# Gated attention and feed-forward block: full-word product parts replaced by half-word parts

**Profile.** One profiled execution on the slowest core, in us unless ns is written; L12 is line 12 of the kernel. 1 busy time (PEld: TensorE's weight loads), 2 busy tenths in 40 slices (PEclk: granted clock), 3 DMA queues, 4 the chain that ended last, 5 costly groups with the idle time before them and its releaser, 6 DMA issues. The chain is left out here.

```text
span 1455.0 us, 19963 instructions
## 1 busy us (share of the span) xinstructions
PE 1411.8 (97%) x6702; PEld 866.9 (60%) x6702; DVE 1138.2 (78%) x1927; ACT 1103.9 (76%) x2007; POOL 510.0 (35%) x654
## 2 busy tenths in 40 slices
PE   4899999999999999999999999999999999999994
PEld 4555666565666656666665666656666665666652
DVE  7976887868778696877869788696877869688685
ACT  4677787778878777887777778777878777778765
POOL 1121433324343342434324243332433324243333
PEclk9999999999999999999999999999999999999997
DMA  4001011010100111020010100101020010101001
GB/s 132 1 1 44 16 41 47 23 51 30 59 15 23 51 37 52 15 69 20 22 52 29 58 16 22 59 30 51 22 66 15 23 51 30 58 15 45 15 23 65
DMA packets 32164, 54.31 MB, mean 37 GB/s; under 512 B 6319, under 2 KB 6842, under 8 KB 32062
## 3 DMA queue, kind: packets, MB, share of 16 engines
q1 hardware_dynamic: 27630, 51.69, 10.6%
q10 hardware_dynamic: 4432, 1.34, 0.4%
HBM read 36.24 MB, written 16.78 MB: 36 GB/s over the span
## 5 line engine op out<-in xcount | busy, mean ns | idle before, releaser
L350 PE MATMUL ring<-x,w_gu 128*128 128x512 f16 x2816 | 744.7, 382 | 4.7 <-DVE ring L1350 3.9
L894 ACT ACTIVATE ring<-ring,ratio 128x512 f32<-128x512 f32 x528 | 348.8, 666 | 199.0 <-PE ring L350 194.9
L1350 DVE TENSOR_SCALAR ring<-ring,ratio 128x512 f32<-128x512 f32 x528 | 393.7, 754 | 91.4 <-PE ring L350 84.0
L350 PEld LDWEIGHTS ring<-x,w_gu 128*128 128x128 f16 x2816 | 217.2, 98 | 329.3 <-issue 119.8
L1714 POOL CAST h_hi<-h 128x512 fp32r<-128x512 f32 x176 | 114.5, 650 | 802.7 <-DVE h L1371 802.7
L375 PE MATMUL y<-h_hi,wd 128*128 128x512 f32 x704 | 365.6, 519 | 3.1 <-POOL h_lo L1716 3.1
L916 ACT ACTIVATE y<-y,ratio_d 128x512 f32<-128x512 f32 x480 | 303.8, 663 | 7.1 <-PE y L376 5.4
L376 PE MATMUL y<-h_lo,wd 128*128 128x512 f32 x704 | 278.5, 396 | 0.0
L1716 POOL TENSOR_TENSOR h_lo<-h,h_hi 128x512 fp32r<-128x512 f32 x176 | 225.8, 1283 | 14.1
L375 PEld LDWEIGHTS y<-h_hi,wd 128*128 128x128 f32 x704 | 133.6, 190 | 69.1 <-POOL h_lo L1716 3.7
L1359 DVE SCALAR_TENSOR_TENSOR th<-th,ring 128x512 f32<-128x512 f32 x176 | 119.9, 681 | 47.0 <-ACT th L905 47.0
(11 more groups left out here) (132 smaller groups left out, 1692.7 us busy)
## 6 DMA issues: line engine op xcount, KB each, us to landing
fin<-in_L_attn_x_dram SPq DMA_DIRECT2D x64, 256.0 KB, 2.9
out_dram<-fin SPq DMA_DIRECT2D x64, 256.0 KB, 2.1
xn<-in_L_attn_x_dram SPq DMA_DIRECT2D x15, 1024.0 KB, 5.7
xn<-in_L_attn_x_dram SPq DMA_DIRECT2D x4, 256.0 KB, 5.6
att<-in_L_attn_Wo_dram SPq DMA_DIRECT2D x1, 1024.0 KB, 9.4
fin<-_ffn_gate_up_packed_dram ACTq DMA_DIRECT2D x2, 352.0 KB, 5.0
fin<-n_L_ffn_down_packed_dram ACTq DMA_DIRECT2D x1, 352.0 KB, 10.4
bias<-in_L_attn_bo_dram SPq DMA_DIRECT2D x1, 256.0 KB, 9.9
```

Of the source, the lines that this page charges most:

```text
L350: last = nc.tensor.matmul(bank[:, :], w_gu[:, k, o:o + P], x16[:, parity, part, k, :], start=(k == 0 and part == 0), stop=(part == 1), ski ...
L894: nc.scalar.activation(bank[:, :], bank[:, :], ACT.Copy, scale=ratio[:, G % STEPS, k:k + 1])\
L1350: nc.vector.tensor_scalar(bank[:, :], bank[:, :], ratio[:, n, k:k + 1], None, ALU.mult)\
```

**Timings so far.**

| what | before |
|---|---|
| time, median of 3 | 1456.99 us |
| time of the profiled execution | 1456.77 us |
| its span | 1455.0 us |
| TensorE busy | 1411.8 us (97%) |
| VectorE busy | 1138.2 us (78%) |
| ScalarE busy | 1103.9 us (76%) |
| GpSimd busy | 510.0 us (35%) |
| half-word gate and up products, 128 x 512 | 2816 |
| full-word down products, 128 x 512 | 2 x 704 |
| full-word V products, 128 x 512 | 3 x 256 |
| full-word G products, 128 x 512 | 3 x 160 |
| full-word SA products in the batches, 128 x 512 | 3 x 60, and 3 x 4 ahead of them |
| load of Wo, from issue to landing | 9.4 us |

**Reference program.**

```python
    state  = einsum('blh,hr->blr', x, Ws)          # H = 512, rank 64
    action = einsum('blh,hr->blr', x, Wa)
    q = einsum('bir,bjr->bij', state, action) / 8  # causal, 512 x 512
    out = einsum('bij,bjh->bih', softmax(q), x)
    s = einsum('bih,ho->bio', out, Wo.T) + bo
...
    gate_up = einsum('bsh,oh->bso', x, w_gu)
    gate, up = (gate_up[..., :I], gate_up[..., I:])    # I = 1408
    h = silu(gate) * up
    y = einsum('bsi,hi->bsh', h, w_down)
    y = y / sqrt(mean(y * y) + 1e-6)
...
x = x + s * silu(y)        # around both, on xn = layernorm(x)
```

**Patch.** The parts of down, SA, V and G become fp16. The normed x, already kept as two fp16 parts for gate and up (times 1024), serves SA and V too; its full-word copies and ScalarE's eight copies a batch that made them go. As fp16 has a smaller range, factors are worked out on the chip at the start: from the sum of squares of Wo and of Ws and Wa (ScalarE squares, TensorE adds over the partitions, GpSimd takes the power -0.5), and from the largest product of scales (VectorE's maximum, a transpose, a second maximum, a product that spreads it). They are folded into scales that were applied already; r2s, one number per token, is one more small operation of GpSimd for each tile of tokens. The state and action products with each other (E) and all transposes stay in full words. The lists of calls of all engines are made anew, in another order of the same calls.

```diff
-        wd = sb("wd", [P, STEPS, HID], F32R)
-        wo_hi = sb("wo_hi", [P, KT, HID], F32R)
-        wsa_hi = sb("wsa_hi", [P, KT, 2 * RANK], F32R)
+        wd = sb("wd", [P, STEPS, HID], F16)
+        wo_hi = sb("wo_hi", [P, KT, HID], F16)
+        wsa_hi = sb("wsa_hi", [P, KT, 2 * RANK], F16)
...
-        xt_hi = sb("xt_hi", [P, KT, SEQ], F32R)
-        xt_lo = sb("xt_lo", [P, KT, SEQ], F32R)
-        v_hi = sb("v_hi", [P, TT, HID], F32R)
+        v_hi = sb("v_hi", [P, TT, HID], F16)
-        pt_hi = sb("pt_hi", [P, SEQ], F32R)
+        pt_hi = sb("pt_hi", [P, SEQ], F16)
-        h_hi = sb("h_hi", [P, 3, SEQ], F32R)
+        h_hi = sb("h_hi", [P, 3, SEQ], F16)
...
+            pe.wait_ge(square_done, 2)
+            nc.tensor.matmul(aux[:, 0:2], ones[:, :], w_square[:, :], start=True, stop=True).then_inc(sum_done, 1)
             for t in range(TT):
                 pe.wait_ge(xn_done, t + 1)
...
+            pe.wait_ge(w_sum_done, 1)
+            pe.wait_ge(s_link, 2)
+            nc.tensor.transpose(aux[0:1, 0:P], s_max[:, :], ident[:, :]).then_inc(s_turned, 1)
+            pe.wait_ge(s_top_done, 1)
+            nc.tensor.matmul(aux[:, 0:1], ones[0:1, :], s_top[:, :], start=True, stop=True).then_inc(s_spread, 1)
             fill("X", 0)
+            pe.wait_ge(s_link, 3)
             fill("X", 1)
...
-            def state_action(k):
-                pairs = ((wsa_hi, xt_hi), (wsa_hi, xt_lo), (wsa_lo, xt_hi))
-                return [(w[:, k, :], v[:, k, :]) for w, v in pairs]
+            def state_action(par, k):
+                return [(w[:, k, :], x16[:, par, part, k, :]) for w, part in ((wsa_hi, 0), (wsa_hi, 1), (wsa_lo, 0))]
...
-                                pairs = ((xt_hi, wo_hi), (xt_lo, wo_hi), (xt_hi, wo_lo))
-                                products += [(v[:, k, tt], w[:, k, :]) for v, w in pairs]
+                                products += [(x16[:, par, part, k, tt], w[:, k, :])
+                                             for part, w in ((0, wo_hi), (1, wo_hi), (0, wo_lo))]
...
-            def xt_parts(B, par, k):
-
-                act.wait_ge(xthi_done, 4 * B + k + 1)
-                nc.scalar.activation(xt_hi[:, k, :], x16[:, par, 0, k, :], ACT.Copy, scale=1.0 / XSCALE)\
-                    .then_inc(xtback_done, 1)
-                act.wait_ge(xtlo_done, 4 * B + k + 1)
-                nc.scalar.activation(x16[:, par, 1, k, :], xt_lo[:, k, :].bitcast(F32), ACT.Copy, scale=XSCALE)\
-                    .then_inc(x16lo_done, 1)
...
+            act.wait_ge(d_wsa, 32)
+            nc.scalar.activation(v_lo[:, 0, :], prob[:, 0, :], ACT.Square, accum_out=w_square[:, 1:2])\
+                .then_inc(square_done, 1)
+            act.wait_ge(d_wo, 16)
+            nc.scalar.activation(v_hi[:, :, :], att[:, :, :], ACT.Square, accum_out=w_square[:, 0:1])\
+                .then_inc(square_done, 1)
             for k in range(KT):
                 xt_high(0, 0, k, x0_bank[k])
...
-                nc.vector.scalar_tensor_tensor(xt_lo[:, k, :], x16[:, par, 0, k, :], -1.0 / XSCALE, bank[:, :],
-                                               ALU.mult, ALU.add).then_inc(xtlo_done, 1)
+                nc.vector.scalar_tensor_tensor(x16[:, par, 1, k, :], bank[:, :], XSCALE, x16[:, par, 0, k, :],
+                                               ALU.mult, ALU.subtract).then_inc(xtlo_done, 1)
...
             for t in range(TT):
                 norm(0, t)
+            dve.wait_ge(sum_done, 1)
+            nc.vector.tensor_scalar(w_sum[:, :], aux[:, 0:2], W_NORM, TINY, ALU.mult, ALU.add).then_inc(w_sum_done, 1)
...
             keep_words()
+            dve.wait_ge(s_turned, 1)
+            nc.vector.reduce_max(s_top[:, :], aux[0:1, 0:P], AX.X).then_inc(s_top_done, 1)
             chunk_values(0)
...
-                        nc.vector.tensor_tensor(v_lo[:, n, :], aux[:, :], v_hi[:, n, :].bitcast(F32), ALU.subtract)\
-                            .then_inc(vlo_done, 1)
+                        nc.vector.scalar_tensor_tensor(v_lo[:, n, :], aux[:, :], V_SCALE, v_hi[:, n, :], ALU.mult,
+                                                       ALU.subtract).then_inc(vlo_done, 1)
...
-                    nc.gpsimd.tensor_tensor(h_lo[:, s, :], h32[:, G % 2, :], h_hi[:, s, :].bitcast(F32),
+                    nc.gpsimd.tensor_tensor(h_lo[:, s, :], h32[:, G % 2, :], h_hi[:, s, :],
                                             ALU.subtract).then_inc(hlo_done, 1)
...
+                    nc.gpsimd.tensor_tensor(r2s[:, t:t + 1], r2[:, t:t + 1], unscale[:, 0:1], ALU.mult)\
+                        .then_inc(r2s_done, 1)
```

More of the change, by code:

```diff
@@ L36, in gated_attention_ffn @@
     XSCALE = 1024.0
+    W_NORM = 2.0 ** -30
+    V_SCALE = 2.0 ** -14
+    H_BOUND = 2.0 ** 8
+    P_LOG = 14.0 * math.log(2.0)
+    TINY = 1e-30
     VALUE = 16384.0
@@ L79, in gated_attention_ffn @@
         const = sb("const", [P, 4, TT], F32)
+        ones = sb("ones", [P, P], F32)
+        w_square = sb("w_square", [P, 2], F32)
+        w_sum = sb("w_sum", [P, 2], F32)
+        w_scale = sb("w_scale", [P, 2], F32)
+        unscale = sb("unscale", [P, 1], F32)
+        q_scale = sb("q_scale", [P, 1], F32)
+        q_minus = sb("q_minus", [P, 1], F32)
+        s_square = sb("s_square", [P, 2 * STEPS, KT], F32)
+        s_max = sb("s_max", [P, 1], F32)
+        s_top = sb("s_top", [1, 1], F32)
+        s_bound = sb("s_bound", [P, 1], F32)
+        h_scale = sb("h_scale", [P, 1], F32)
+        sc_y = sb("sc_y", [P, KT], F32)
+        r2s = sb("r2s", [P, TT], F32)
         CONSTS = (-0.5, LN_EPS, 4.0 / HID, 4.0 * RMS_EPS)
         xn = sb("xn", [P, TT, HID], F32)
-        xt_hi = sb("xt_hi", [P, KT, SEQ], F32R)
-        xt_lo = sb("xt_lo", [P, KT, SEQ], F32R)
         x16 = sb("x16", [P, 2, 2, KT, SEQ], F16)
@@ L135, in gated_attention_ffn @@
         raw_d = x16_1[0:STEPS, 2 * INNER:2 * INNER + HID]
-        wsa32 = prob[:, 0, :].rearrange("p (k r) -> p k r", k=KT)
+        wsa32, wsa_scaled = (prob[:, n, :].rearrange("p (k r) -> p k r", k=KT) for n in range(2))
         d_wsa, d_scales, d_gu, d_wo, d_down, d_bo = (
@@ L144, in gated_attention_ffn @@
         scale_fill, scale_done = sem("scale_fill"), sem("scale_done")
+        square_done, sum_done, w_sum_done, w_scale_done, attn_scale = (
+            sem(n) for n in ("square_done", "sum_done", "w_sum_done", "w_scale_done", "attn_scale"))
+        s_link, s_turned, s_top_done, s_spread = (sem(n) for n in ("s_link", "s_turned", "s_top_done", "s_spread"))
         wsa_split, wsa_done = sem("wsa_split"), sem("wsa_done")
@@ L167, in gated_attention_ffn @@
                              "ptlo_done", "rinv_done", "att_done"))
[L168 to L171, removed]
+        xthi_done, xtlo_done = sem("xthi_done"), sem("xtlo_done")
+        sq_done, msq_done, r2_done, r2s_done, ytanh_done, fa_done, fb_done, add_done = (
+            sem(n) for n in ("sq_done", "msq_done", "r2_done", "r2s_done", "ytanh_done", "fa_done", "fb_done", "add_done"))
         xr_loaded = [sem(f"xr_loaded{n}") for n in range(2)]
@@ L308, in _ @@
             for k in range(KT):
-                pe.wait_ge(xtback_done, k + 1)
-                for n, (w, v) in enumerate(state_action(k)):
+                for n, (w, v) in enumerate(state_action(0, k)):
                     last = nc.tensor.matmul(ring[2][:, :], w, v, start=(k == 0 and n == 0), stop=(k == KT - 1 and n == 2))
@@ L426, in aux_half @@
                             for k in range(KT):
-                                products += state_action(k)
+                                products += state_action(1 - par, k)
                         elif kind == "V":
@@ L508, in iteration @@
                     gate(1, 3)
-                    aux_half(4, 0)
+                    aux_half(3, 0)
                     gate(2, 0)
+                    aux_half(3, 1)
                     up(1, 1)
                     gate(2, 1)
+                    fill("W", 2)
+                    up(2, 0)
+                    gate(2, 2)
+                    aux_half(4, 0)
+                    down(0, 0)
                     up(1, 2)
-                    gate(2, 2)
-                    up(2, 0)
+                    gate(2, 3)
@@ L539, in iteration @@
                     aux_half(8, 0)
+                    gate(4, 1)
+                    up(3, 2)
+                    up(4, 0)
                     down(1, 3)
-                    gate(4, 0)
-                    up(3, 2)
+                    gate(4, 2)
                     aux_half(9, 0)
-                    down(2, 0)
-                    gate(4, 1)
+                    up(4, 1)
+                    gate(4, 3)
+                    up(3, 3)
                     aux_half(10, 0)
                     aux_half(10, 1)
-                    up(3, 3)
@@ L592, in iteration @@
+                    down(4, 3)
                     down(5, 0)
+                    up(7, 0)
                     down(5, 1)
-                    up(6, 2)
+                    aux_half(19, 0)
+                    gate(8, 0)
```

(150 more changed lines are left out.)

643 lines of the change are left out of this document (306 added, 337 removed).

**Estimate beforehand.** The prediction took TensorE's product slots to bound the kernel: 1457 us, less 64 saved on TensorE, plus 4 for the longer start and 5 for waits, gives 1402 us, with 1388 to 1424 us 8 times in 10.

**Outcome.** The kernel now needs 1.8% less time.

The changed kernel takes 1431.8 us, the median of 4 runs (1428.73 to 1433.43), beside 1457.32 us of the kernel before: a ratio of 0.9823, 95% interval 0.9804 to 0.9842. It is 25.5 us faster; the forecast was 55 us. The profiled execution took 1430.45 us, its span is 1428.7 us.

What follows compares the result with a forecast made beforehand.

Steps and rivals of the forecast that it cites:

- the products' slot: On TensorE: 2,848 full-word products become half-word ones, each slot about 0.018 us shorter, saving 51 us.
- The borders between kinds: On TensorE: changes between full-word and half-word products cost about 0.02 us each; some 45 in each of 16 batches go, 13 us.
- waits of the tighter schedule: Across engines: less slack adds 5 us of waits, which the anew made call order should hold low.
- 83% of a batch: On VectorE: its work of about 69.5 us would be 83% of a batch shortened from about 87 to about 83.5 us.
- The start: TensorE's first transposes come after Wo's sum of squares; VectorE waits there and for the turned maximum: 4 us given back.
- The way to the other side: Quicker TensorE catches up with rescaling on VectorE and ScalarE; waits eat all 64 us: 1461 us; slower by over 0.2%: 0.06.

**Why the prediction was right in direction and wrong in size.**

**The gain is the products' slot, as forecast.** The kernel took 1431.8 instead of 1457.3 us, 25.5 us less, where 55 us less had been forecast. The forecast said that 2,848 full-word products would each come about 0.018 us nearer to the next. Measured: 0.233 us became 0.216 us, and the slots of a batch went from 85.6 to 82.6 us, 3.03 us, or 48 us in 16 batches, where 51 us had been set down. With the half-word parts alone, in the old order of calls, the kernel took 1429.79 us against 1431.8 us with the new order, so the parts made the gain and the order added nothing. What within a full-word product takes the 17 ns was not tested. Its weight load takes 190 ns instead of 98 ns in the profile, but that overlaps the product before.

**The borders between kinds were priced too high.** The forecast took 0.02 us off for each of 45 borders a batch, 13 us, from a half-word slot of 0.214 us that no row showed. The slot is 0.216 us. Without the two longest waits of a batch before and the five longest after (below), 0.8 us stood over the slots and 0.6 us do now: 0.2 us, or some 4 us in 16 batches. TensorE's saving without waits is thus some 52 us, not 64.

**The waits were the step that failed.** For waits of the tighter schedule 5 us were added, with the trust that the new order would hold them low. Five waits in each batch hold 1.86 us, where the kernel before had two of 0.31 us together. That is 1.55 us more, about 23 us in 15 batches, and the largest part of the missing 30 us. The largest, 0.83 us, is shown: VectorE's norm of the fourth tile of tokens runs beside GpSimd's subtraction that makes the low part of a hidden tile, takes 1.38 instead of 0.54 us, and stands in the chain that frees the one bank of attention. With that subtraction cut to 8 of 512 columns, and no call moved, the norm took its normal time, the wait fell to 0.20 us, a batch from 85.07 to 84.46 us and the kernel from 1431.8 to 1423.41 us: 8.4 us. The 0.20 us left are the way from TensorE's last product into the bank through VectorE's reading and back; the kernel before had 0.14 us there. A second collision of the same two engines (a gating product of 1.13 instead of 0.74 us) stands ahead of a wait of 0.30 us. With the product moved behind the rescaling that TensorE waits for, out of the subtraction's way, that wait went, and 5 us with it (1436.35 to 1431.1 us, in a kernel with the norms moved as well); whether the collision or the order alone made this wait was not parted. These two are some 13 us. The other three, 0.17 to 0.28 us each behind readings by ScalarE and VectorE, were not taken apart by a run.

**VectorE's share of the whole was the wrong measure.** The forecast saw VectorE at 83% of a batch and took that for room. It has 81% over the span, yet in the 30 us that begin 15 us after the first transpose of a batch's down result it is busy for 28.5 us (14.53 and 13.93 of 15 us). The next thought, that this full stretch costs the time, fell as well. With three rescalings moved from VectorE to ScalarE the kernel took 1435.32 us, no less: VectorE's gating product collided for longer (1.68 instead of 1.13 us), and what was still won went into waiting for TensorE's last score tile ahead of the same chain. And a move of the two norms out of GpSimd's way but ahead of a product that TensorE needs took 1436.35 us. Only where the chain itself became shorter did time go: the same kernel with the rescalings moved took 1426.53 us once its norms stood where VectorE waits for that score tile.

**The start cost about 6 us, not 4.** The forecast saw that the transposes would wait for the sum of squares of Wo and VectorE for the maximum. With constants in place of all factors the kernel took 1425.85 us, 6.0 us less than the changed kernel. The longer start by itself came out near the forecast: in the profiles it puts TensorE 4.2 us back at its first product of gate and up. The other part was not in the sum: TensorE's granted clock was 0.50, the lower level (1.2 GHz), from 36.7 to 40.1 us and from 60.6 to 64.0 us, behind idle stretches of 2.2 and 2.1 us, and with constants it was 1.00 behind the same idle stretches. Single runs of either kernel lie 3 to 5 us apart, so the 6 us are rough.

**The sum.** TensorE's saving 52 instead of 64 us, waits 23 instead of 5, start 6 instead of 4: 12 + 18 + 2 = 32 us less gain than forecast. The last batch, which prepares no next one, gave 1.7 us more than such a batch was reckoned to give. That leaves 30 us, and 29.8 us were measured; how the time over the slots before divides into borders and short waits is an estimate. The way to the other side that was named (waits eat everything, 1461 us) is what happened in part: they ate 23 us.

**What to carry to other kernels.**

When the engine that bounds a kernel gets quicker by a few per cent, price the others by their chains, not by their share of the span: find each reading that gives a bank back, and what stands ahead of it on its engine since that engine last waited. Two operations that cost 0.5 and 1.2 us apart can cost 0.8 us more together; look where VectorE's operations on SBUF fall beside GpSimd's before moving calls, and move them to where the engine waits anyway, not ahead of work that the bounding engine needs.

**What the runs showed of the hardware.**

In the pairs seen here VectorE and GpSimd hold each other up on SBUF, and whole operations at a time. VectorE's norm (one SBUF tile to itself) took 0.54 us alone and 1.38 us when it began 0.27 us into GpSimd's subtraction, ending 0.28 us behind it. Cut to 8 of 512 columns, the norm took 0.28 us alone and still 1.17 us beside the subtraction: it was held and not slowed in proportion. The subtraction itself had begun 0.36 us before the end of the norm ahead and took 1.37 instead of 1.15 us. VectorE's product of two SBUF tiles took 1.13 instead of 0.74 us beside such a subtraction, and 1.68 us where the two began together. The Trainium skill's page "SBUF — State Buffer", section "Who interferes with whom", says that VectorE and GpSimd share one pair of ports as an exclusive lock, taken by VectorE's operations in a 2-port mode and by those with two SBUF inputs against a GpSimd operation that reads SBUF, and that the later one blocks until the first ends. The trace agrees for the norm and for the product, with 0.84 and 0.39 us; in which mode the norm ran, no row names.
